# Second self attention of a two-layer decoder: rotated rows summed on VectorE, values projected ahead of the heads, weight splits on ScalarE and VectorE

**Profile.** The page is one execution under the profiler, slowest core; times in us unless marked ns, Lnnn a source line. Parts: engine busy times, 40 slices in busy tenths (PEclk is TensorE's granted clock), DMA queues, the critical chain, the costliest instruction groups (busy, mean ns, idle before and its releaser), DMA issues.

```text
span 713.7 us, 10322 instructions; the slowest of 8 cores (705.3 to 713.7 us)
## 1 busy us (share of the span) xinstructions
PE 631.8 (89%) x3718; PEld 477.4 (67%) x3718; DVE 500.3 (70%) x804; ACT 364.4 (51%) x565; POOL 156.8 (22%) x124
## 2 busy tenths in 40 slices
PE   7998999999999885899999988658967896989898
PEld 3785554778887664678888766527855473776676
DVE  4886476556368775489999879498367457775594
ACT  5433688412224142578877867553244403787572
POOL 2002231312242127112111331063234007000000
PEclk8989999999989998899999999979998999899999
DMA  7497876332040133887699999664100483741842
GB/s 210 148 252 197 214 167 216 95 136 75 0 148 22 68 110 132 265 279 266 224 325 311 340 334 322 233 183 163 63 0 1 126 170 119 183 113 39 294 170 74
DMA packets 51682, 121.08 MB, mean 170 GB/s; under 512 B 8160, under 2 KB 28192, under 8 KB 43312
## 3 DMA queue, kind: packets, MB, share of 16 engines
q1 hardware_dynamic: 45008, 99.19, 45.1%
q0 software_dynamic: 4464, 17.31, 7.6%
q10 hardware_dynamic: 2160, 3.93, 1.4%
HBM read 111.10 MB, written 18.61 MB: 182 GB/s over the span
## 4 chain that ended last, share of the span: by engine, by line
PE 60%; issue 12%; DVE 11%; DMA 7%; ACT 6%; POOL 4%; SPq 1%; ACTq 0%; POOLq 0%; DVEq 0%
PE PSUM L479 39%; PE PSUM L496 4%; DMA RAW<-weights_in,more_i 3%; PE PSUM L796 2%; PE PSUM L2460 2%; POOL f_rows_in L1426 2%; PE PSUM L762 2%; PE PSUM L2267 1%; ACT PB L2608 1%; ACT WR L451 1%; PE PSUM L2082 1%; PE PSUM L2080 1%; PE PSUM L784 1%; DVE st L528 1%; PE PSUM L975 1%
## 5 line engine op out<-in xcount | busy, mean ns | idle before, releaser
L479 PE MATMUL PSUM<-WR,XT 128*128 128x512 f32 (+1 forms) x792 | 187.6, 389 | 3.0 <-DVE XT L506 1.3
L479 PEld LDWEIGHTS PSUM<-WR,XT 128*128 128x128 f32 x792 | 144.9, 194 | 33.3 <-issue 4.4
L479 PE MATMUL PSUM<-WR,SRC 128*128 128x512 f32 x336 | 85.4, 408 | 5.7 <-DVE XT L506 4.1
L479 PEld LDWEIGHTS PSUM<-WR,SRC 128*128 128x128 f32 x336 | 64.4, 196 | 20.3 <-issue 7.2
L464 POOL TENSOR_TENSOR WR<-RAW,WR 128x2048 fp32r<-128x2048 f32 x11 | 51.5, 4686 | 89.0 <-DVE WR L438 88.6
L496 PE MATMUL PSUM<-ident,PB 128*128 128x128 f32 x292 | 44.9, 289 | 17.1 <-DVE PB L2332 5.7
L464 DVE TENSOR_TENSOR WR<-RAW,WR 128x2048 fp32r<-128x2048 f32 (+1 forms) x31 | 51.7, 1692 | 5.6 <-ACT WR L451 5.6
L496 PEld LDWEIGHTS PSUM<-ident,PB 128*128 128x128 f32 x292 | 35.4, 147 | 27.9 <-DVE PB L2332 7.4
L451 ACT ACTIVATE WR<-RAW 128x2048 fp32r<-128x2048 f32 (+1 forms) x27 | 40.6, 1528 | 19.0 <-DMA RAW<-weights_in 9.9
L501 ACT ACTIVATE XT<-PSUM 128x512 fp32r<-128x512 f32 x49 | 27.8, 598 | 41.6 <-PE PSUM L496 40.6
L845 DVE TENSOR_REDUCE nmx<-PSUM 128x1 f32<-128x384 f32 (+3 forms) x48 | 27.6, 593 | 21.6 <-PE PSUM L763 21.0
(11 more groups left out here) (321 smaller groups left out, 1307.7 us busy)
## 6 DMA issues: line engine op xcount, KB each, us to landing
RAW<-weights_in SPq DMA_DIRECT2D x34, 1024.0 KB, 7.2
Q<-weights_in SPq DMA_DIRECT2D x8, 1024.0 KB, 7.1
ROW<-weights_in SPq DMA_DIRECT2D x5, 1024.0 KB, 7.5
CT<-ctxT_in SPq DMA_DIRECT2D x17, 256.0 KB, 4.1
f_rows_in<-idle_rows SPq DMA_DIRECT2D x2, 1920.0 KB, 9.0
QS<-f_rows_in SPq DMA_DIRECT2D x15, 256.0 KB, 7.6
f_rows_out<-PB ACTq DMA_DIRECT2D x15, 256.0 KB, 5.9
k_hl<-SRC SPq DMA_DIRECT2D x14, 256.0 KB, 4.2
```

Of the source, the lines that this page charges most:

```text
L479: ins = pe.matmul(dst, lhs(l, kb), rhs(r, kb), start=first and kb == 0 and n == 0, stop=last and kb == blocks - 1 and n == 2)
```

**Timings so far.**

| what | value |
| --- | --- |
| time, median of 3 runs | 716.59 us (713.58 to 719.57) |
| time of the profiled execution | 715.48 us |
| its span, slowest core (core 3) | 713.7 us |
| spans of the 8 cores | 705.3 to 713.7 us |
| granted TensorE clock of core 3 | 0.942 |
| busy: PE / PEld / DVE / ACT / POOL | 631.8 / 477.4 / 500.3 / 364.4 / 156.8 us |
| chain that ended last | PE 60%, issue 12%, DVE 11%, DMA 7%, ACT 6%, POOL 4% |

**Computes.**

```python
def _L1_attn_ref(x, gamma, w_qkv, w_out):     # HEADS 16, DIM_HEAD 64, KV_HEADS 4
    x_n = x / jnp.maximum(norm, 1e-12) * DIM ** 0.5 * gamma
    qkv = (x_n @ w_qkv).reshape(b, n, HEADS + 2 * KV_HEADS, DIM_HEAD)
    ...
    q = q * cos + _rotate_half(q) * sin       # _rotate_half(t) = concat(-t2, t1)
    k = k * cos + _rotate_half(k) * sin
    ...
    sim = jnp.einsum('bihd,bjhd->bhij', q, k) # causal mask, softmax
    out = jnp.einsum('bhij,bjhd->bihd', attn, v)
    return out.reshape(b, n, DIM_INNER) @ w_out
...
# cross attention after it: q from x (X1q), k and v of text and image context
q = rms_norm(linear(x, q_w, q_b), norm_q_w)
k_img = rms_norm(linear(ctx_img, k_img_w, k_img_b), norm_k_img_w)
v_img = linear(ctx_img, v_img_w, v_img_b)     # X1vi
```

**Change tried.**

- Rotation: VectorE subtracts and adds the two terms in place in SBUF (`a1_dve_rotate`) after writing them; TensorE turns the sums with one matmul for each block of 32 columns, where it had two. The negative identity goes.
- Values: `a1_pe_v(0)` and `(1)` stand in the front between the key and query stacks, and their copies on ScalarE too. The stacks take PSUM banks 0, 1, 4, 5 in place of 0, 1, 6, 7.
- Weight splits: the high parts of A1o0, A1o1 and X1vi are on ScalarE and the remainders on VectorE, where GpSimd did both. They stand at heads 4, 7, 8, 11 and behind the heads. The loads come in the order A1o0, context, A1o1, X1vi, X1q, with other places for X1vi and X1q; the load of X1o is in the next stage.
- Border: the image values of the last two context jobs are projected behind the output projection, the last one in the cross attention's front; two groups of `keep_warm` matmuls go.

The diff, without two hunks that only drop the negative identity:

```diff
@@ -69,10 +69,10 @@
     HOMES[n] = ((1, 2, 0, 4)[i % 4], (2, 1, 0, 2, 1, 0)[i] if i < 6 else (3, 4, 2, 1, 0)[(i - 6) % 5])
-HOMES |= {"X1ki": (2, 0), "A1kv": (0, 2), "A1q0": (1, 1), "A1q1": (4, 0), "X1vi": (1, 1), "A1o0": (0, 0), "A1o1": (2, 1),
-          "X1q": (0, 0), "X1o": (1, 1)}
+HOMES |= {"X1ki": (2, 0), "A1kv": (0, 2), "A1q0": (1, 1), "A1q1": (4, 0), "A1o0": (0, 0), "A1o1": (2, 1), "X1vi": (1, 0),
+          "X1q": (0, 1), "X1o": (1, 1)}
 HOME_ORDER = list(HOMES)
-LAST_HOMES = HOME_ORDER[-2:]
+LAST_HOMES = ("X1vi", "X1o")
@@ -349,8 +348,8 @@
-        ON_POOL = ("X1vi", "A1o0", "A1o1", "X1o", "F1h0")
-        ON_SCALAR = ("A0q", "A0k", "A0v", "X1k", "X1v", "X1ki", "A1kv", "A1q0", "A1q1")
+        ON_POOL = ("X1o", "F1h0")
+        ON_SCALAR = ("A0q", "A0k", "A0v", "X1k", "X1v", "X1ki", "A1kv", "A1q0", "A1q1", "A1o0", "A1o1", "X1vi")
@@ -2029,7 +2027,7 @@
-        STACK_RING, ACC_BANKS = (0, 1, 6, 7), (6, 7)
+        STACK_RING, ACC_BANKS = (0, 1, 4, 5), (6, 7)
@@ -2077,18 +2075,13 @@
             for n in range(4):
-                pe.matmul(dst[32 * n:32 * n + 32, :], rows[:, 0, (first, second)[n % 2], :], ident[:], start=True, stop=False)
-            for n in range(4):
-                ins = pe.matmul(dst[32 * n:32 * n + 32, :], rows[:, 1, (second, first)[n % 2], :],
-                                (minus, ident)[n % 2][:], start=False, stop=True)
+                ins = pe.matmul(dst[32 * n:32 * n + 32, :], rows[:, 0, (first, second)[n % 2], :], ident[:], start=True, stop=True)
             return ins
...
             ps = open_bank(pe, key, STACK_RING)
-            if t == 0:
-                pe.wait_ge(*when("minus", 0))
-            pe.wait_ge(*freed(("A1", "k", t)))
+            pe.wait_ge(*when("k_rotated", t))
             for g in range(4):
@@ -2097,8 +2090,7 @@
             if g == 0:
-                for part in range(2):
-                    pe.wait_ge(*freed(("A1", "q", part)))
+                pe.wait_ge(*when("q_rotated", 1))
             for p in range(4):
@@ -2118,10 +2110,12 @@
             a1_pe_key_stack(pe, 0)
+            a1_pe_v(pe, 0)
             a1_pe_keys(pe, 2)
...
             a1_pe_keys(pe, 3)
+            a1_pe_v(pe, 1)
             a1_pe_query_stack(pe, 1)
@@ -2140,6 +2134,14 @@
             ins.then_inc(*frees(key))
+            v.wait_ge(*freed(key))
+            a1_dve_rotate(v, PB[:, 2 + 2 * part:4 + 2 * part, :].rearrange("t c (b h n) -> t c b h n", b=2, h=2)).then_inc(
+                *mark("q_rotated", part))
+
+
+        def a1_dve_rotate(v, rows):
+            v.tensor_tensor(rows[:, 0, :, 0, :], rows[:, 0, :, 0, :], rows[:, 1, :, 1, :], ALU.subtract)
+            return v.tensor_tensor(rows[:, 0, :, 1, :], rows[:, 0, :, 1, :], rows[:, 1, :, 0, :], ALU.add)
@@ -2154,6 +2156,9 @@
             ins.then_inc(*frees(key))
+            v.wait_ge(*freed(key))
+            a1_dve_rotate(v, MR[:, 1 + t % 2, :].rearrange("t (c b h n) -> t c b h n", c=2, b=1, h=2)).then_inc(
+                *mark("k_rotated", t))
@@ -2216,8 +2221,10 @@
             a1_act_key_hi(act, 0)
+            a1_act_v(act, 0)
             a1_act_query_hi(act, 0)
             a1_act_key_hi(act, 1)
+            a1_act_v(act, 1)
             a1_act_query_hi(act, 1)
@@ -2229,6 +2236,7 @@
                 t = 2 * i + j
+                act.wait_ge(*when("rs", ("A1", t)))
                 ins = act.activation(V1[:, t, :], bank(key)[:, j * 256:(j + 1) * 256], ACT.Copy, scale=rs[:, 0, t:t + 1])
@@ -2275,14 +2283,11 @@
                 a1_pe_scores(pe, i)
-            a1_pe_v(pe, 0)
             for i in range(NH):
...
                 turn(pe, ("A1", "pT", i), a1_probs(i), PT_RING)
-                if i == 0:
-                    a1_pe_v(pe, 1)
                 if i == 3:
@@ -2290,7 +2295,6 @@
             a1_pe_values(pe, 1)
-            x1_pe_context(pe, QJOB - 2, "v")
             key = ("A1", "y")
@@ -2302,7 +2306,7 @@
                 last_use[f"A1o{r}"] = done
-            x1_pe_context(pe, QJOB - 1, "v")
+            x1_pe_context(pe, QJOB - 2, "v")
@@ -2315,12 +2319,16 @@
                     v.tensor_reduce(low[:, 0, i:i + 1], bank(("A1", "s", i)), AX.X, ALU.min).then_inc(*mark("a1_low", i))
-                if i == 3:
+                if i == 2:
                     x1_dve_context(v, QJOB - 1)
-                if i == 5:
+                if i == 6:
                     x1_dve_rows(v, QJOB - 1)
-                if i == 10:
+                if i == 7:
+                    split_lo(v, "A1o0")
+                if i == 9:
                     x1_dve_normed(v, QJOB - 1)
+                if i == 11:
+                    split_lo(v, "A1o1")
                 if i == 13:
@@ -2335,10 +2343,9 @@
                 v.tensor_tensor(dst, src, a1_out(gg, 0)[0].bitcast(F32), ALU.subtract).then_inc(*frees(("A1", "acc", gg)))
-            x1_dve_values(v, QJOB - 2)
+            split_lo(v, "X1vi")
             split_hi(v, "X1q")
-            for part in range(KB // 2):
-                split_lo(v, "X1q", part, hi_whole=True)
+            split_lo(v, "X1q", 0, hi_whole=True)
             add_to_x(v, OWN, ("A1", "y"), -1.0)
@@ -2356,12 +2363,14 @@
                     a1_act_turned(act, h - 2)
-                if h < 2:
-                    a1_act_v(act, h)
-                if h == 2:
+                if h == 0:
                     x1_act_context(act, QJOB - 1)
-                if h == 5:
+                if h == 4:
+                    split_hi_act(act, "A1o0")
+                if h == 7:
                     x1_act_square(act, QJOB - 1)
+                if h == 8:
+                    split_hi_act(act, "A1o1")
                 if h == 12:
@@ -2369,6 +2378,7 @@
             a1_act_hi(act, 1)
+            split_hi_act(act, "X1vi")
@@ -2386,13 +2396,7 @@
             a1_front_pool(pool)
-            split_hi(pool, "X1vi")
-            split_lo(pool, "X1vi")
-            split_hi(pool, "A1o0")
-            split_lo(pool, "A1o0")
             x1_pool_norm(pool, QJOB - 1)
-            split_hi(pool, "A1o1")
-            split_lo(pool, "A1o1")
@@ -2405,13 +2409,11 @@
             sp.wait_ge(*when("back", (1, NT - 1)))
-            load_chunk(sp, "X1vi")
+            load_chunk(sp, "A1o0")
             x1_load_context(sp, QJOB - 1)
-            load_chunk(sp, "A1o0")
-            load_chunk(sp, "A1o1")
+            for chunk in ("A1o1", "X1vi", "X1q"):
+                load_chunk(sp, chunk)
             x1_sp_store(sp, QJOB - 1)
-            for chunk in ("X1q", "X1o"):
-                load_chunk(sp, chunk)
@@ -2463,13 +2465,12 @@
         def x1_pe(pe):
-            keep_warm(pe, HIGH, 6)
             ln_turn(pe, "X1", OWN, HIGH)
...
             xt_last["X1"] = ("X1", "k", QJOB)
+            x1_pe_context(pe, QJOB - 1, "v")
             x1_pe_context(pe, TEXT_JOBS, "v")
-            keep_warm(pe, HIGH, 6)
             x1_pe_queries(pe)
@@ -2533,18 +2534,19 @@
             ln_stats(v, "X1", OWN)
-            for part in range(KB // 2, KB):
+            for part in range(1, KB):
                 split_lo(v, "X1q", part, hi_whole=True)
...
             x_key[OWN] = ("x_bias", 0)
-            x1_dve_values(v, QJOB - 1)
+            x1_dve_values(v, QJOB - 2)
             ln_lo(v, "X1", OWN)
...
             x1_dve_queries(v)
+            x1_dve_values(v, QJOB - 1)
             x1_dve_values(v, TEXT_JOBS)
@@ -2637,6 +2639,7 @@
             x1_sp_keys(sp, 1)
+            load_chunk(sp, "X1o")
```

More of the change, by code:

```diff
@@ L192, in decoder @@
         RT = vflat[:, 1088:1344].rearrange("p (t c f) -> p t c f", t=NT, c=2)
-        minus = vflat[:, 1344:1344 + P]
         BIAS, BIAS_RAW = QS[:, 4:7, :], PB[:, 0:3, :]
@@ L1669, in f0_dve @@
                     f0_dve_own_spots(v)
-                    v.tensor_scalar(minus[:], ident[:], -1.0, None, ALU.mult).then_inc(*mark("minus", 0))
                 if 1 <= b <= NT:
```

**Estimate beforehand.** The prediction saw VectorE and TensorE taking turns, neither full, with waiting made by the work order. Heads -11.7, front +0.7, tail -3 and +1.5 made -12.5 us; less 1.5 us taken off, it forecast 705.5 us, range 698 to 713.

**Effect.** Change in run time: -2.5%.

The kernel takes 698.69 us (median of 4 runs, 693.33 to 700.9) against 715.94 us before (median of 4, 713.58 to 719.57). The ratio is 0.9746 with a 95% interval of 0.9707 to 0.9784; that is 0.0254 x 716 = 18.2 us less, where 11.1 us less was forecast.

The account below looks back on a forecast made before the run.

Parts of the forecast that it names:

- the stalls: Second self attention's heads: two VectorE operations held up during GpSimd's weight splits become undisturbed once those splits go, -7 us.
- the new splits: Heads: ScalarE and VectorE take two splits each, on VectorE at most 2.8 us each, half counted as exposed, +3 us.
- the wait for the context product: Heads: VectorE's early idle wait of 5.54 us for a product delayed by the first blocked operation shrinks, -2 us.
- Values: The value projections, two pieces of 2.87 us, leave the heads (-5.7 us) and arrive ahead of them (+5.7 us).
- Front: Ahead of the heads: half the turning goes, -7; projections arrive, +5.7; VectorE's sums delay the first key stack, +2; together +0.7 us.
- Tail: After the heads: 12 of 36 matmuls no longer precede the output projection, -3 us; the wait they covered shows, +1.5 us.
- The deduction: On ScalarE: 1.5 us taken off the summed gain for splits and turned tiles that meet badly.
- The other side: Heads: stalls only cover other waits; sums (+2), splits (+5.6) against about 3 us gain, some 721 us; slower by over 1%: 0.04.

**Why the prediction had the direction right and the gain too small.**

The forecast was 705.5 us, a gain of 11.1 us; measured were 698.69 us, and by the ratio a gain of 18.2 us (0.0254 x 716). The median of the runs stands at the lower end of the range of 698 to 713 us, and 0.9746 of the 715.94 us before is 697.8 us, just below it. The sum of the prediction (-11.0 us) and the stages measured (-18.3 us) differ by 7.3 us: 3.8 us in what it said of the stalls, the new splits and the wait for the context product, 0.7 in the values, 1.5 in the front, 1.5 in a deduction that nothing bore out, and -0.2 behind the heads.

**The main cause.** GpSimd no longer splits weights while the heads run. In the kernel before, its long instructions lay there:

```profile
527.41 4.50 POOL L464 TENSOR_TENSOR WR<-RAW,WR 128x2048 fp32r<-128x2048 f32 x1
...
542.69 1.92 POOL L438 CAST WR<-RAW 128x2048 fp32r<-128x2048 f32 x1
544.68 4.58 POOL L464 TENSOR_TENSOR WR<-RAW,WR 128x2048 fp32r<-128x2048 f32 x1
```

With only the splits of the two output projection weights moved to ScalarE and VectorE, in the kernel before, the heads went from 45.1 to 37.2 us and the kernel to 0.9895 of its time (0.9825 to 0.9964). Next comes the rotation: with its terms added in PSUM again, the kernel after has 4.6 us more in the front (44.8 against 40.2 us) and a ratio of 0.9837 in place of 0.9746. The new places of the context's work bring 1.9 us, the border behind the heads (order of the products and the dropped `keep_warm` matmuls, not taken apart) 1.3 us, and the value projections 0.9 us net: put back, they make the heads 6.4 us longer and the front 5.6 us shorter. These five make 7.9 + 4.6 + 1.9 + 1.3 + 0.9 = 16.6 of the 18.3 us by which the stages became shorter. The other 1.7 us lie in the front and have no experiment; single cores differ by 2 us there. The parts depend on where they are measured: with the splits back on GpSimd, the kernel after has heads 4.9 us longer (33.8 against 28.9 us) and not 7.9.

**The step that failed: the size of the stalls.** The prediction took two VectorE operations that last 4.56 and 3.95 us beside GpSimd's splits at their own excess, 7 us, set 3 us for the new splits against it, and gave 2 us more for a shorter wait for the context product: 6 us net. Measured are 7.9 us for the splits and 1.9 us for the new places of the context's work, 9.8 us. The 3 us were good: with the two new splits shrunk to two columns the heads are 2.5 us shorter. So the stalls had cost 7.9 + 2.5 = 10.4 us gross, if the new splits cost in the kernel before what they cost in the kernel after. What was missed can be seen in the stretches of the kernel before (window, length, PE, PEld, DVE, ACT, POOL, PEclk, DMA share, GB/s):

```profile
528.00:533.00 5.00, 0.00 (x0) 0.00 (x0) 4.96 (x4) 1.02 (x3) 3.91 (x1) 0.90 0.00 0
533.00:541.00 8.00, 7.89 (x26) 5.81 (x26) 2.43 (x7) 2.57 (x6) 0.00 (x0) 0.63 0.01 3
```

TensorE stands still for the whole of the stall, and when the stall is over it gets a mean clock of 0.63, between its two levels of 1.2 and 2.4 GHz (0.5 and 1.0). The 8 us behind the stall hold 7.9 us of matmuls, and VectorE, which had just been the one waited for, now waits for them. The Trainium skill, "TensorE: Matmul & The Clock Gate", section "What's actually happening", states that an idle TensorE falls to half rate, 1.2 GHz; the rows agree, with a mean of 0.63 behind 5 us without a matmul.

This slow work is on the path. From the chain that ended last, the same work up to the context product, first in the kernel before, then with only the splits moved:

```profile
533.11 1.12 PE PSUM L496 x4
...
536.38 3.97 PE PSUM L479 x12
540.38 0.69 DVE AO L1953
```

```profile
530.78 0.66 PE PSUM L496 x4
...
532.62 2.77 PE PSUM L479 x12
535.42 0.69 DVE AO L1953
```

It takes 540.38 - 533.11 = 7.27 us at the low clock and 535.42 - 530.78 = 4.64 us at a clock of 1.00, 2.6 us that come on top of the 3.87 us of the stall itself. These are the slowest cores of the two runs. That the clock alone can be worth some 1.5 us of the heads is shown by cores of one kernel too: with the splits moved, four cores took 38.0 us at 0.96, and three 36.4 to 36.5 us at 1.00. A third, small stall was also left out: a scaling of 1.33 us beside GpSimd's cast, 0.8 us more than its 0.49. How much of the second and third stall and of the clock behind them lay on the path was not taken apart.

**Values.** The prediction counted -5.7 us in the heads and +5.7 us in the front. Measured by putting them back: -6.4 and +5.6 us. Right but for 0.7 us.

**Front.** Forecast +0.7 us (-7 for half of the turning, +5.7 for the projections, +2 for VectorE's sums); measured -0.8 us (41.0 to 40.2 us), a difference within what single cores of one run show. The delay of the first key stack was 2 us as forecast (19.2 to 21.2 us in the median; three cores of the kernel before stood at 20.0 to 20.2). The turning takes 8.4 us in all now. With the rotation back in PSUM, TensorE filled 25.9 of 26 us: the front is TensorE's, so what its matmuls lose counts, apart from VectorE's 2 us.

**Context.** The shorter wait for the context product was put at -2 us; putting its work back at the old heads costs 1.9 us. That this agrees is in part luck: the prediction's reason was that the first stall had delayed the product, and a part of the wait indeed went with the splits alone (5.54 to 2.91 us on the slowest cores); the new places then took it from 2.90 to 1.73 us.

**Tail.** -3 us for the product that no longer stands ahead of the output projection, +1.5 us for the wait it covered. The trace has 1.57 us of that wait and 5.74 us of matmuls in place of 8.87 us: -1.6 us, and -1.3 us up to the cross attention's scores.

**The deduction** of 1.5 us for splits that meet badly on ScalarE had no row behind it, and the heads at 28.9 us on all cores show no such meeting beyond the 2.5 us already counted.

**The other side.** The prediction's way to a slower kernel was that the stalls only covered other waits, at 721 us. The kernel before with the splits alone moved refutes it: the stalls went and 7.9 us of the heads went with them.

**What to carry to other kernels.**

Where an engine that stands off the path shares something with one that is on it, price its work by what the other engine's operations become beside it. The excess of the blocked operations is not yet the price: here 8.2 us of excess were worth about 10.4 us in the kernel before (if the new splits cost there what they cost in the kernel after), and 10.0 us of excess 7.4 us in the kernel after with the splits back on GpSimd. So follow the chain behind a stall, and look there at TensorE's granted clock and at who then waits for it. In these traces a long GpSimd operation cost nothing to VectorE work that read PSUM. And work that takes nearly the same time in either place, like the value projections here (6.4 us in the heads, 5.6 us in the front), brings little by its move.

**What the runs showed of the hardware.**

Three kinds of VectorE operations on SBUF became long beside GpSimd's work on 128x2048 in SBUF: the scaling of 128x512 (0.49 us alone), the subtraction with both inputs in SBUF (0.68 us alone), and a product and sum with both inputs in SBUF (0.74 us alone). One that starts while GpSimd works does not become slower in proportion: it ends shortly after GpSimd's instruction, whatever is left of that. The scalings of 1.33, 3.95, 3.96 and 4.53 us all ended 0.3 us after it; the subtraction of 4.56 us in the kernel before ended at 532.45 us, 0.5 us after a GpSimd subtraction that ran from 527.41 for 4.50 us, and the third kind took 2.35 us and ended 0.5 us after a cast. Subtractions with one input in PSUM took 0.69 us beside such a GpSimd instruction, and a reciprocal of 128x1 in SBUF, at 537.10 us beside the one of 4.82 us, kept its 0.15 us. The Trainium skill, "SBUF — State Buffer", section "Who interferes with whom", states that VectorE and GpSimd share one pair of ports as an exclusive lock, so that the one that comes second is blocked until the first has finished, and that an operation with at most one SBUF input outside the two-port modes doesn't contend. The traces agree on both: 4.53 us in one case, 0.69 us in the other. In which mode the scaling ran, no trace shows. GpSimd too took a little longer where its instruction began while a blocked VectorE operation was still on record (4.82 in place of 4.6 us, 2.08 in place of 1.9 us); what it pays when VectorE comes first with a long operation isn't shown here.

TensorE's clock after the stalls was not expected at this size: 0.63 on average over the 8 us that follow one in the kernel before, and 0.50 for 3 us in the kernel after with the splits back on GpSimd, each time after about 5 us in which TensorE did at most 0.14 us of work.
